# A half-precision copy with a bias in place of a fifth product: attention and quantized feed-forward on one core

**Trace summary.** The page is one execution under the profiler, slowest core; times in us unless marked ns, Lnnn a source line. Parts: engine busy times, 40 slices in busy tenths (PEclk is TensorE's granted clock), DMA queues, the critical chain, the costliest instruction groups (busy, mean ns, idle before and its releaser), DMA issues.

```text
span 173.5 us, 6183 instructions
## 1 busy us (share of the span) xinstructions
PE 148.0 (85%) x1949; PEld 92.1 (53%) x1979; DVE 145.2 (84%) x677; ACT 133.2 (77%) x235; POOL 107.6 (62%) x273
## 2 busy tenths in 40 slices
PE   1978897899999999999999999999999998864621
PEld 1954564455555555555555555555555554442310
DVE  2446755899999999999999998989898889899941
ACT  1178888888988888899999999888888888743300
POOL 6157556667676767676767676768686555446210
PEclk9999999999999999999999999999999999999655
DMA  1999991000000000000000000000000000000100
GB/s 31 281 322 335 308 335 35 6 0 17 19 15 19 17 19 17 19 17 21 15 19 15 21 15 21 15 21 15 21 15 19 15 15 21 15 21 17 30 15 21
DMA packets 12945, 9.60 MB, mean 55 GB/s; under 512 B 1008, under 2 KB 12272, under 8 KB 12912
## 3 DMA queue, kind: packets, MB, share of 16 engines
q1 hardware_dynamic: 11424, 8.39, 16.3%
q10 hardware_dynamic: 1488, 0.80, 1.6%
HBM read 7.09 MB, written 2.10 MB: 53 GB/s over the span
## 4 chain that ended last, share of the span: by engine, by line
PE 55%; issue 13%; DVE 7%; ACT 3%; POOL 1%; ACTq 0%; DVEq 0%; POOLq 0%
PE scores L690 17%; PE outs L713 12%; PE ups L667 7%; PE outs L772 5%; PE ups L759 4%; PE turned L728 3%; PE turned L679 3%; PE turned L784 3%; DVE h L980 2%; PE gates L739 1%; ACT qT L524 1%; DVE h_peak L986 1%; POOL hr L432 1%; PE turned L785 1%; DVE x_all L1012 1%
## 5 line engine op out<-in xcount | busy, mean ns | idle before, releaser
L533 ACT ACTIVATE probs<-scores,bias_all 128x2048 f32<-128x2048 f32 x32 | 63.1, 1970 | 14.5 <-PE scores L690 9.7
L690 PE MATMUL scores<-qT,kT 32*128 32x512 f32 x256 | 36.5, 639 | 4.2
L713 PE MATMUL outs<-probs,v_ones 128*32 128x128 f32 x1024 | 34.6, 276 | 0.0
L423 POOL TENSOR_SCALAR xr<-xc,x_fac 128x128 f32<-128x128 f32 x32 | 11.8, 368 | 28.0 <-issue 24.8
L713 PEld LDWEIGHTS outs<-probs,v_ones 128*32 128x32 f32 x1024 | 26.0, 109 | 4.9 <-issue 2.1
L432 POOL TENSOR_SCALAR hr<-h,h_fac 128x512 f32<-128x512 f32 x32 | 22.1, 690 | 5.4 <-issue 3.8
L980 DVE SCALAR_TENSOR_TENSOR h<-ups,prod_s,silu_g 128x512 f32<-128x512 f32 x32 | 23.5, 735 | 0.5 <-issue 0.5
L559 ACT ACTIVATE tanh_g<-gates,gate_s 128x512 f32<-128x512 f32 x32 | 22.0, 688 | 0.5 <-remote 0.3
L986 DVE TENSOR_REDUCE h_peak<-h 128x1 f32<-128x512 f32 x32 | 21.6, 676 | 0.1
L970 DVE SCALAR_TENSOR_TENSOR silu_g<-tanh_g,gates 128x512 f32<-128x512 f32 x32 | 21.5, 671 | 0.0
L667 PE MATMUL ups<-ident_f,q_apart 128*128 128x128 f32 x128 | 20.1, 279 | 1.6 <-POOL q_apart L384 0.9
(11 more groups left out here) (92 smaller groups left out, 297.8 us busy)
## 6 DMA issues: line engine op xcount, KB each, us to landing
ctx_all<-in_ctx SPq DMA_DIRECT2D x1, 2048.0 KB, 15.1
result<-x_all SPq DMA_DIRECT2D x32, 64.0 KB, 1.5
ctx_all<-in_ctx SPq DMA_DIRECT2D x1, 1024.0 KB, 11.9
ctx_all<-in_ctx SPq DMA_DIRECT2D x2, 256.0 KB, 7.0
ctx_all<-in_ctx SPq DMA_DIRECT2D x1, 512.0 KB, 9.6
x_all<-in_x SPq DMA_DIRECT2D x1, 512.0 KB, 9.5
x_all<-in_x SPq DMA_DIRECT2D x2, 128.0 KB, 5.8
w_raw<-in_w_gate ACTq DMA_DIRECT2D x1, 256.0 KB, 6.9
```

What stands on the lines that cost most here:

```text
L533: act.activation(probs[:, p, :, :].rearrange("p h q -> p (h q)"), scores[:, :], ACT.Exp, bias=bias_all[:, t.at(k)], scale=SCALE).then_inc( ...
L690: last = pe.matmul(scores[:, 512 * g:512 * (g + 1)], kT[rows, p, :], qT[rows, p, :], start=True, stop=True)
L713: last = pe.matmul(sums_ps[32 * c:32 * (c + 1), 128 * r:128 * (r + 1)], pair[:, 32 * i:32 * (i + 1)], probs[:, p, 2 * (4 * r + c) + i, :], ...
```

**Timings so far.**

| what | value |
|---|---|
| time, median of 3 runs | 175.76 us (175.52 to 175.9) |
| profiled execution: its time | 175.24 us |
| profiled execution: its span | 173.5 us |
| busy, share of the span | PE 148.0 us (85%), DVE 145.2 (84%), ACT 133.2 (77%), POOL 107.6 (62%) |
| L567 ACT copy of the turned product, 128x256 f32, x32 | 12.8 us, mean 401 ns |
| L524 ACT copy of the queries, 128x512 f32, x32 | 19.6 us, mean 612 ns |
| L785 the fifth product, in the chain of work that ended last | 0.06 us a step |
| last batch: L567, L784, L785, L1012 (finish) start at | 168.36, 168.80, 169.20, 169.55 us |

**Task.**

```python
# x (32,128,128), ctx (32,128,256), seq_len (32,1), b (128,), w_gate, w_up (512,128), w_down (128,512)
def weight_quant(w):
    scale = 1.0 / clip(mean(abs(w)), 1e-05)
    return clip(round(w * scale), -1.0, 1.0) / scale
def act_quant(x):
    scale = 127.0 / clip(max(abs(x), axis=-1, keepdims=True), 1e-05)
    return clip(round(x * scale), -128.0, 127.0) / scale
def bitlinear(x, w):
    return einsum('bsi,oi->bso', act_quant(x), weight_quant(w))
# attention: 16 heads of width 8, query = layernorm(x), keys and values = halves of ctx
x = x + attention(ctx, layernorm(x), b, seq_len)
y = layernorm(x)
x = x + bitlinear(silu(bitlinear(y, w_gate)) * bitlinear(y, w_up), w_down)
```

**Modification.** ScalarE's copy reads 512 half-precision numbers and writes 512 half-precision numbers, adding -1536 to each, where it moved 256 32-bit words. The fifth product goes, with its two constants, the column sums, their copy, and the two waits in the first batches that stood for them. PE's waits in `sum_keys` for batches 1 and 2 become the general one on the copy of the sums.

```diff
-            pool.memset(shares_h[:], -HALF_AT / 128).then_inc(halves_made, 1)
...
-            def w_columns_out():
-                act.wait_ge(w_columned, 1)
-                act.activation(w_columns[:, :], outs[:, 0:D], ACT.Copy).then_inc(w_columns_ready, 1)
...
-                act.activation(hqT[:, p, :, :].rearrange("p c s -> p (c s)").bitcast(F32), hq_ps, ACT.Copy).then_inc(hqT_done, 1)
+                act.activation(hqT[:, p, :, :].rearrange("p c s -> p (c s)"), hq_ps.bitcast(F16), ACT.Copy, bias=-HALF_AT).then_inc(hqT_done, 1)
...
-                t.once(w_columns_out, 4)
...
-            def w_column_sums():
-                pe.wait_ge(sums_out, 2)
-                pe.wait_ge(w_ready[DOWN], 1)
-                pe.wait_ge(halves_made, 3)
-                for c in range(NC):
-                    last = pe.matmul(outs[:, 0:D], ones_h[:, :], w_downT[:, c, :], start=(c == 0), stop=(c == NC - 1))
-                last.then_inc(w_columned, 1)
...
-                elif t.has(k - 3):
-                    pe.wait_ge(sums_out, t.count(k - 1))
-                elif t.has(k - 2):
-                    pe.wait_ge(w_columns_ready, 1)
                 elif t.has(k - 1):
                     pe.wait_ge(sums_out, t.count(k - 1))
...
                 for c in range(NC):
-                    pe.matmul(down_ps, hqT[:, p, c, :], w_downT[:, c, :], start=(c == 0), stop=False)
-                pe.matmul(down_ps, shares_h[:, :], w_columns[:, :], start=False, stop=True).then_inc(downed, 1)
+                    last = pe.matmul(down_ps, hqT[:, p, c, :], w_downT[:, c, :], start=(c == 0), stop=(c == NC - 1))
+                last.then_inc(downed, 1)
...
-                t.once(w_column_sums, 4)
...
-            pe.wait_ge(halves_made, 3)
+            pe.wait_ge(halves_made, 2)
```

More of the change, by code:

```diff
@@ L119, in attention_feed_forward @@
         w_downT = sb("w_downT", [128, NC, D], F16)
-        w_columns = sb("w_columns", [128, D], F16)
         ones_h = sb("ones_h", [128, 128], F16)
-        shares_h = sb("shares_h", [128, 128], F16)
         ident_h = sb("ident_h", [128, 128], F16)
@@ L222, in attention_feed_forward @@
         w_consts = sem("w_consts")
-        halves_made, w_columned, w_columns_ready = sem("halves_made"), sem("w_columned"), sem("w_columns_ready")
+        halves_made = sem("halves_made")
         w_scaled = [sem("w_gate_scaled"), sem("w_up_scaled"), sem("w_down_scaled")]
```

**Forecast.** A loop over ScalarE and TensorE was taken to set the 4.40 us step. The sum was 175.76 + 0.15 + 0.1, the last for the drain, giving 176.0 us, in a range of 174.9 to 177.1 us.

**After the run.** The edit cost 1.1% of the run time.

The kernel after takes 177.49 us (177.43 to 177.89, 4 runs) against 175.64 us before (175.49 to 175.9, 4 runs). The ratio is 1.0109, 95% interval 1.0088 to 1.0129: slower by 1.1%, and above the range of the prediction.

A forecast was written before the change was run, and what follows sets the result against it.

The forecast's parts named there:

- what the copy costs by itself: ScalarE's copy growing from 256 to 512 columns: 0.61 us for 0.40, about 0.21 us more a step.
- the exponential isn't pushed by the copy itself: ScalarE is idle 0.44 to 0.46 us before the exponential, so the wider copy doesn't make it start later.
- I expect most of that to be absorbed: 0 to 0.02 us a step: VectorE about 0.1 us late after tanh, ahead of the query transposes; mostly absorbed, 0.3 us estimated in all, at most 0.6.
- its other way: Slower alternative: late query transposes on TensorE in every second step, costing 1 to 1.5 us; slower overall had chance 0.36.
- the fifth product gives nothing back: TensorE, between scores and attention sums: its 0.06 us a step, some 1.7 us over 28 steps, is mostly idle time moved.
- The rival that gave each step's 0.06 us back: TensorE itself limits the step, time 174.2 us; faster by over 0.2% had chance 0.22.
- the drain: Last steps, copy on the path: plus 0.21 us, minus about 0.10 us for the product at the lower clock.
- the start: Beginning of the program: the removed column sums hide behind the key copy and give nothing.

**Why the prediction was wrong.**

The prediction was 176.0 us, unchanged or slightly slower, in a range up to 177.1 us; the kernel took 177.49 us, 1.85 us over the one before.

**The main cause is that the wider copy delays tanh, and through VectorE the next step.** With the copy widened alone the kernel lost 1.39 us (176.92 against 175.53). With the copy equally wide but tanh issued ahead of it in all steps but the drain's, it lost 0.33 us (175.70 against 175.37), and the step went from 4.45 back to 4.40 us. In the two profiled executions the stretch from the first to the last exponential grew by 1.20 us, the start by 0.87, the drain by 0.50; 2.57 us in all, in an execution of after that was 0.40 us longer than its median. TensorE's granted clock has no part in the steps: it is 1.00 there in both.

**Right: what the copy costs by itself.** 0.61 us for 0.40 was expected from the copy of the queries, and 594 for 401 ns was measured. Half the bytes per number bring nothing: the copy of 512 fp32 numbers takes 600 ns. The Trainium skill, page "ScalarE: Activation LUTs", section "What ACT_TABLE_LOAD costs", states 0.833 ns per element and partition whatever the function, fp32 and bf16 alike. By that 256 more elements are an estimate of 0.21 us; the trace has 0.19 us by length and 0.20 by the spacing to tanh (0.47 for 0.27 us), so it agrees, here with fp16.

**Right: the exponential isn't pushed by the copy itself.** ScalarE had 0.44 to 0.46 us idle before it, and still has 0.15 to 0.18 us in after. It comes later because the scores do. Idle time before the busiest instruction told only that this one instruction has room, not that the one between has.

**Wrong: "I expect most of that to be absorbed: 0 to 0.02 us a step".** This is the step that failed: the step grew by 0.05 us, and the steps together by 1.20 us. The prediction's sum had 0.15 us for them, and even that is not the 0.3 us that its own sentence gives. It followed the delay from the copy to tanh, silu (VectorE's product of tanh and gates), h and the query transposes, and stopped there. But the query transposes feed the copy of the queries, which stands on ScalarE just ahead of the copy in question: the path closes into a loop. Lines of the timeline of before:

```profile
89.42 0.60 ACT L524 ACTIVATE qT<-ups 128x512 f32<-128x512 f32 x1
...
93.75 0.62 ACT L524 ACTIVATE qT<-ups 128x512 f32<-128x512 f32 x1
...
94.23 0.42 ACT L567 ACTIVATE hqT<-outs 128x256 f32<-128x256 f32 x1
...
94.56 0.69 ACT L559 ACTIVATE tanh_g<-gates,gate_s 128x512 f32<-128x512 f32 x1
...
95.47 0.67 DVE L970 SCALAR_TENSOR_TENSOR silu_g<-tanh_g,gates 128x512 f32<-128x512 f32 x1
...
96.65 0.75 DVE L980 SCALAR_TENSOR_TENSOR h<-ups,prod_s,silu_g 128x512 f32<-128x512 f32 x1
...
97.54 0.63 PE L667 MATMUL ups<-ident_f,q_apart 128*128 128x128 f32 x4
...
98.21 0.60 ACT L524 ACTIVATE qT<-ups 128x512 f32<-128x512 f32 x1
```

The loop can be summed from the starts of before: queries' copy to turned copy 0.49 us (89.42 to 89.91), the wide copy to tanh 0.48 (as the copy of the queries, of the same width, to its follower: 93.75 to 94.23), tanh to its end 0.69, from there to silu 0.03 (as in the last batch of before, the shortest gap there), silu to h 1.18 (95.47 to 96.65), h to the query transposes 0.89 (to 97.54), those to the queries' copy 0.67 (to 98.21). That is 4.43 us, above the 4.40 us a step of before, where the old spacing of 0.27 us from copy to tanh gives 4.22. Measured: 4.45. A loop that is short by 0.18 us takes a cost of 0.21 us only in part, and the rest returns in every step. There was no slack at the last places to absorb it: the query transposes started 0.14 us after h's end before the change too (97.40 to 97.54). What slack there was lay ahead of silu, 0.22 us in these lines and 0.08 us in the later steps. Seen once the delay is small: tanh's reader starts about 0.11 us later; seen as a loop it costs about 0.05 us in each of some 24 steps, from the seventh on. The prediction had late query transposes "in every second step, 1 to 1.5 us" as its other way; they came in every one of these steps, 1.20 us in all.

**Right: the fifth product gives nothing back.** With it taken out alone the step stayed at 4.40 us. It stands between the scores and the attention sums, in time that the sums don't need: before, they end at 92.80 us and ScalarE copies them at 93.18. A chain of waits in which TensorE leads (55% of the span on the page of before, VectorE 7%) was no proof that TensorE is the limit. The rival that gave each step's 0.06 us back, 174.2 us, is refuted.

**Too small: the drain.** It was put at plus 0.21 for the last copy and minus 0.10 for the product, +0.1 us, and is +0.50. The last batch's tanh also stands behind a copy, of the batch two before, and comes 0.39 us later after the last exponential (13.50 us, at 164.05, against 13.11); the last copy and product then add 0.11 us, as the prediction had it. TensorE's granted clock is 0.50 from 162 us on in the kernel before, which is the last 7% of the span, and from 164 us on in the kernel after.

**Not foreseen: the start.** With the product taken out alone the kernel was slower by 0.53 us (176.06 against 175.53, ratio 1.0045, 1.0009 to 1.0081), and its first exponential 0.55 us later, at unchanged steps. Adding 36 products that never run to the kernel after, as many as the change had removed, brought the first exponential from 14.28 back to 13.39 us and the total to 176.97 us. That speaks for the length of TensorE's program and against the missing work, but isn't proof: the padded kernel ran on another chip than the experiments without the product, one execution of each was profiled, and in time the padding gave back 0.25 us (1.60 us lost against 1.85), inside the noise of the two ratios. What is seen in all eight traces is that inputs land later without the product: the 0.5 KB of key bias lands 5.0 to 5.2 us after its issue with the product or the padding, 5.6 to 6.0 us without. What would make them late, whether where inputs and program lie in memory or the fetching of instructions, wasn't tried and stays open.

**What to carry to other kernels.**

A delay that reaches a stage feeding back into its own start must be added up around the whole loop and compared with the period, not with the slack at each place. For every engine in a steady pipeline, write down all the loops that pass through the instruction to be lengthened; here a second loop stood 0.18 us under the period, and 0.21 us were added to it. When an instruction must grow, let the one that others wait for go first: the swap of tanh and the copy gave the whole step back, though the same order in the drain cost 0.9 us. And a change of under 1% should be checked for the start on its own: here the first exponential came 0.5 to 0.9 us later than before in every kernel without the fifth product.

**What the runs showed of the hardware.**

- Inputs can land later when TensorE's program is shorter: with 32 to 36 of its products gone the first exponential came at 13.96 to 14.28 us in place of 13.32 to 13.49. With 36 products added in a branch that isn't taken it came at 13.39 us, and VectorE used the 0.5 KB of key bias at 6.45 in place of 7.34 us; this was one execution on another chip.
- ScalarE's copy goes by elements: 512 fp16 numbers out of PSUM took 594 ns, 512 fp32 numbers 600, and the bytes of these 512 fp16 numbers moved as 256 fp32 words 401 ns. Adding a constant cost nothing: 594 ns with and without it.
